# Spectral filter of a four-layer network: DRAM transpositions loaded chunk by chunk behind their stores

## What was changed

A row chunk n now takes the rows n, n + 7, n + 14, ... A chunk's store writes DRAM in the order (part, row, column); a load brings one chunk's rows, for all columns of one of three tiles, to eight partitions per part. Two of the tiles are `xn` and `x_cols`, which hold nothing here; the third is a single `colin`. The loads of chunk n - 1 follow the store of chunk n. The row loads go likewise chunk by chunk into `xn`, behind the stores of `colout`; the last are split between SyncE and ScalarE. `xn` loses its row of ones, which GpSimd writes again between layers 2 and 3. The counts of warming products change.

```diff
-SPREAD_WAIT, TURN_WAIT = 25, 14
+SPREAD_WAIT, TURN_WAIT, REST_WAIT, ROWS_WAIT = 25, 10, 8, 3
...
-        colin = [sb(f"colin{i}", [128, NB2, HF]) for i in range(R)]
-
+        colin = sb("colin", [128, W - 2 * SHARE, HF])
+        shared = [tile[:, 0:SHARE * HF].rearrange("p (f h) -> p f h", h=HF) for tile in (s.xn, s.x_cols_tile)]
+        columns = [(shared[0], 0, SHARE), (shared[1], SHARE, SHARE), (colin, 2 * SHARE, W - 2 * SHARE)]
...
+        def store_columns(eng, n):
+            dram = s.turn_dram[0]
+            for part in range(2):
+                dst = bass.AP(dram.tensor, dram.offset + (part * W + n * NB2) * W * HF,
+                              [(HF, W), (W * HF, NB2), (1, HF)])
+                eng.dma_start(dst, rowf[n % R][part * RI:part * RI + W, :, :]).then_inc(rowf_stored[n % R], 16)
+
+        def load_columns(eng, n, r):
+            dram = s.turn_dram[0]
+            tile, first, count = columns[r]
+            for part in range(2):
+                a = tile[part * RI + n:part * RI + n + 1, 0:count, :].rearrange("p f h -> p (f h)")
+                src = bass.AP(dram.tensor, dram.offset + ((part * W + n * NB2) * W + first) * HF,
+                              [(W * HF, NB2), (1, count * HF)])
+                eng.dma_start(bass.AP(a.tensor, a.offset, [(NC2 * a.ap[0][0], NB2), *a.ap[1:]]), src).then_inc(
+                    columns_loaded[r], 16)
+
+        def load_rows(eng, n, part):
+            dram = s.turn_dram[1]
+            for parity in range(2):
+                src = bass.AP(dram.tensor, dram.offset + ((part * RI + parity) * KHP + FIRST[n]) * C,
+                              [(C, KEPT[n]), (2 * KHP * C, W // 2), (1, C)])
+                at = part * RI + parity * KHP + FIRST[n]
+                eng.dma_start(s.rowin[at:at + KEPT[n], :, :], src).then_inc(s.rows_moved, 16)
...
                 for n in range(NC2):
...
+                    for i in range(3):
+                        moved(sp, ("dft1", n, i))
+                    store_columns(sp, n)
+                    if n == 0:
+                        sp.wait_ge(gaps_clear, len(columns))
+                    else:
+                        sp.wait_ge(rowf_stored[(n - 1) % R], 32 * ((n - 1) // R + 1))
+                        for r in range(len(columns)):
+                            load_columns(sp, n - 1, r)
+                sp.wait_ge(rowf_stored[(NC2 - 1) % R], 32 * ((NC2 - 1) // R + 1))
+                for r in range(2):
+                    load_columns(sp, NC2 - 1, r)
+                full(sp, ("dft2", SHARE // NB2 - 1, 3))
+                for n in range(NC2):
+                    sp.wait_ge(colout_stored[n % R], 16 * (n // R + 1))
+                    load_rows(sp, n, 0)
                     if n + 1 < NC2:
...
+                        load_rows(sp, n, 1)
...
-                            w = twice[0:C + 1, n * NB2 + 2 * i + e, :]
+                            w = twice[0:C + 1, (2 * i + e) * NC2 + n, :]
...
-                        if n == 0 and i < 2:
-                            pe.wait_ge(turn_first, 32)
-                        else:
-                            pe.wait_ge(colin_loaded[n % R], 32 * (n // R + 1))
+                        if i == 0 and n in HOME_FROM:
+                            pe.wait_ge(columns_loaded[HOME_FROM.index(n)], 32 * NC2)
...
                 down(NC2 - 1)
+                take(pe, "rest")
+                stay_warm(nc, s, ps("rest"), REST_WAIT)
...
+                act.wait_ge(rowf_stored[(NC2 - 1) % R], 32 * ((NC2 - 1) // R + 1))
+                load_columns(act, NC2 - 1, 2)
...
-                for i in range(R):
-                    act.wait_ge(colout_stored[i], 16 * ((NC2 - i + R - 1) // R))
-                act.wait_ge(padded, 16)
-                for n in range(NC2):
-                    load_rows(act, n)
+                act.wait_ge(colout_stored[(NC2 - 1) % R], 16 * ((NC2 - 1) // R + 1))
+                load_rows(act, NC2 - 1, 1)
...
+                    if n == NCH:
+
+                        full(pool, ("inv2", NCH - 1))
+                        pool.wait_ge(hq_pool, NCH)
+                        nc.gpsimd.memset(s.xn[C:C + 1, :], 1.0).then_inc(ones_back, 1)
+                        pool.wait_ge(ones_back, 1)
...
+                    if n == 0:
+                        stay_warm(nc, s, ps(("inv2", n)), ROWS_WAIT)
+                        pe.wait_ge(s.rows_moved, 64 * NC2)
                     for e in range(NB2 // 2):
-                        if n == 0 and e == 0:
-                            stay_warm(nc, s, ps(("inv2", n)), TURN_WAIT)
-                            pe.wait_ge(s.rows_first, 32)
-                        if e == (NB2 // 4 if n == 0 else 0):
-                            pe.wait_ge(s.rows_loaded[n], 32)
```

More of the change, by code:

```diff
@@ L71 @@
             for n in range(1, NC2)]
+SHARE = 2 * NB2
+HOME_FROM = [0, 2, 4]
 HALVES = [[f for f in chunk if f < KH] for chunk in SPECTRA]
@@ L1402, in filter_products @@
         keys += (spec[n + 1] if n + 1 < NC2 else []) + back[n] + ([("down", n - 1)] if n else [])
-    keys += [("down", NC2 - 1)]
+    keys += [("down", NC2 - 1), "rest"]
     return keys
@@ L1429, in filter_layer @@
         mirrored = [sb(f"mirrored{i}", [128, 2, HF]) for i in range(R)]
-        gaps_clear, impulse, padded = sem("gaps_clear"), sem("impulse"), sem("padded")
-        turn_first = sem("turn_first")
+        gaps_clear, impulse = sem("gaps_clear"), sem("impulse")
         rowf_stored = [sem(f"rowf_stored{i}") for i in range(R)]
-        colin_loaded = [sem(f"colin_loaded{i}") for i in range(R)]
+        columns_loaded = [sem(f"columns_loaded{r}") for r in range(len(columns))]
         colout_stored = [sem(f"colout_stored{i}") for i in range(R)]
-        local = [gaps_clear, impulse, padded, turn_first, *rowf_stored, *colin_loaded, *colout_stored]
@@ L1438, in load_columns @@
[L1438 to L1456, removed]
+        local = [gaps_clear, impulse, *rowf_stored, *columns_loaded, *colout_stored]
@@ L1460, in _ @@
             def _(pool):
-                for i in range(R):
-                    nc.gpsimd.memset(colin[i][:], 0.0).then_inc(gaps_clear, 1)
-                pool.wait_ge(gaps_clear, R)
+                for r, (tile, _, _) in enumerate(columns):
+                    nc.gpsimd.memset(tile[:, :, :], 0.0).then_inc(gaps_clear, 1)
+                    pool.wait_ge(gaps_clear, r + 1)
             @block.sync
             def _(sp):
-                sp.wait_ge(gaps_clear, R)
-                sp.dma_start(s.turn_dram[1][:, KH:KHP, :], colin[0][:, 0:KHP - KH, 0:C]).then_inc(padded, 16)
@@ L1469, in _ @@
                 for n in range(NC2):
-                    if n + 1 < NC2:
[L1471 to L1474, removed]
-                    else:
[L1476 to L1480, removed]
@@ L1481, in _ @@
-                for i in range(R):
-                    sp.wait_ge(rowf_stored[i], 16 * ((NC2 - i + R - 1) // R + (2 if i == (NC2 - 1) % R else 0)))
-                sp.wait_ge(padded, 16)
-                for n in range(NC2):
-                    if n >= R:
-                        full(sp, ("dft2", n - R, 3))
-                    load_columns(sp, n)
+                    for i in range(3):
[7 more added lines that the diff above has]
+                            load_columns(sp, n - 1, r)
@@ L1521, in dft2 @@
                             stay_warm(nc, s, ps(key), TURN_WAIT)
-                        if n == 0 and i < 2:
-                            pe.wait_ge(turn_first, 32)
-                        else:
-                            pe.wait_ge(colin_loaded[n % R], 32 * (n // R + 1))
+                        if i == 0 and n in HOME_FROM:
+                            pe.wait_ge(columns_loaded[HOME_FROM.index(n)], 32 * NC2)
                         for e in range(2):
                             f = n * NB2 + 2 * i + e
+                            tile, first, _ = columns[min(f // SHARE, 2)]
                             last = nc.tensor.matmul(ps(key)[:, e * HF:(e + 1) * HF], k["m2"][:, f * 128:(f + 1) * 128],
-                                                    colin[n % R][:, 2 * i + e, :], start=True, stop=True)
+                                                    tile[:, f - first, :], start=True, stop=True)
                         last.then_inc(filled(key), 1)
@@ L1577, in _ @@
                         if n >= R and i == 0:
-                            act.wait_ge(rowf_stored[n % R], 16 * (n // R))
+                            act.wait_ge(rowf_stored[n % R], 32 * (n // R))
                         nc.scalar.activation(rowf[n % R][:].rearrange("p n h -> p (n h)")[
@@ L1717, in late_layers @@
         hq_pool, hq_act, hq_dve = sem("hq_pool"), sem("hq_act"), sem("hq_dve")
+        ones_back = sem("ones_back")
         gram, gram_k = sb("gram", [C + 1, C + 1]), sb("gram_k", [C + 1, C])
         kv, kvw, allw = sb("kv", [C, C]), sb("kvw", [C, C]), sb("allw", [C + 1, C])
-        local = [act1_ready, lifted, added, hq_pool, hq_act, hq_dve, s.rows_first, *s.rows_loaded]
```

(23 more changed lines are left out.)

## The computation

```python
t = _to_tokens(x)                                   # (B, 3136, 96)
# _L2_attn_ref(_ln_t(t)):
h = jnp.einsum('bnc,hc->bnh', x, w1)                # 96 -> 192
h = jax.nn.relu(_bn(h, ...))
X = jnp.fft.fft(h, axis=1, norm='ortho')            # over the 3136 tokens
xr = jax.nn.relu(X.real * rd - X.imag * idg + rb)
xi = jax.nn.relu(X.imag * rd + X.real * idg + ib)
y = jnp.fft.ifft(xr + 1j * xi, axis=1, norm='ortho').real
o = jnp.einsum('bnh,ch->bnc', y, w2)                # 192 -> 96
t = t + _bn(o, ...)
t = t + _L2_ffn_ref(_ln_t(t), ...)
```

## Where the time went without the edit

| | before |
|---|---|
| time, median of 3 | 551.32 us |
| time of the profiled execution | 548.75 us |
| span of its slowest core (core 3) | 547.0 us |
| spans of all cores | 539.8 to 547.0 us |
| TensorE busy | 478.0 us (87%) |
| VectorE busy | 288.8 us (53%) |
| ScalarE busy | 159.4 us (29%) |
| GpSimd busy | 52.8 us (10%) |
| DMA | 49.19 MB, 33479 packets |

### One profiled run, no edit

The page is one execution under the profiler, slowest core; times in us unless marked ns, Lnnn a source line. Parts: engine busy times, 40 slices in busy tenths (PEclk is TensorE's granted clock), DMA queues, the critical chain, the costliest instruction groups (busy, mean ns, idle before and its releaser), DMA issues. The chain is left out here.

```text
span 547.0 us, 7415 instructions; the slowest of 8 cores (539.8 to 547.0 us)
## 1 busy us (share of the span) xinstructions
PE 478.0 (87%) x2813; PEld 366.1 (67%) x2813; DVE 288.8 (53%) x600; ACT 159.4 (29%) x320; POOL 52.8 (10%) x41
## 2 busy tenths in 40 slices
PE   2899989999999877598999997999799549889993
PEld 1488778767889644147887766775799437676661
DVE  3698799656864351632224256540343005994667
ACT  4420212310202121145111133232122202982475
POOL 6200430000000000060300001000000000210011
PEclk9999998999999989697587997999999859999568
DMA  8800001702253542147920610235763130000002
GB/s 228 276 2 1 0 0 27 204 26 86 60 170 111 144 132 65 50 118 212 323 109 1 148 30 11 116 128 199 159 138 80 59 87 0 2 1 1 0 14 77
DMA packets 33479, 49.19 MB, mean 90 GB/s; under 512 B 6164, under 2 KB 29124, under 8 KB 32516
## 3 DMA queue, kind: packets, MB, share of 16 engines
q1 hardware_dynamic: 28596, 45.92, 29.0%
q10 hardware_dynamic: 4848, 2.80, 1.9%
HBM read 30.39 MB, written 18.32 MB: 89 GB/s over the span
## 5 line engine op out<-in xcount | busy, mean ns | idle before, releaser
L512 PE MATMUL psum<-stream_high,wconv_high 128*98 128x392 f32 (+1 forms) x248 | 81.5, 329 | 0.0
L512 PE MATMUL psum<-stream_high,wconv_low 128*98 128x392 f32 (+1 forms) x248 | 80.4, 324 | 0.0
L512 PE MATMUL psum<-stream_low,wconv_high 128*98 128x392 f32 (+1 forms) x248 | 80.4, 324 | 0.0
L160 PE MATMUL psum<-small_consts 128*128 128x320 f32 x162 | 53.5, 482 | 24.5 <-PEq L2115 14.1
L160 PEld LDWEIGHTS psum<-small_consts 128*128 128x128 f32 x162 | 33.0, 212 | 38.8 <-issue 19.5
L512 PEld LDWEIGHTS psum<-stream_high,wconv_high 128*98 128x98 f32 x248 | 41.8, 169 | 6.1 <-issue 2.2
L553 PE MATMUL psum<-band,vt 112*32 112x336 f32 (+6 forms) x312 | 40.4, 644 | 5.9 <-DMA band<-image 5.9
L512 PEld LDWEIGHTS psum<-stream_low,wconv_high 128*98 128x98 f32 x248 | 41.9, 169 | 3.9
L512 PEld LDWEIGHTS psum<-stream_high,wconv_low 128*98 128x98 f32 x248 | 41.6, 168 | 4.1
L553 PEld LDWEIGHTS psum<-band,vt 112*32 112x32 f32 x312 | 22.1, 129 | 23.5 <-issue 19.8
L1751 POOL CAST hq<-act 128x448 fp8e5<-128x448 f16 x14 | 10.3, 736 | 191.2 <-DVE act L1956 180.3
(11 more groups left out here) (265 smaller groups left out, 847.1 us busy)
## 6 DMA issues: line engine op xcount, KB each, us to landing
band<-image SPq DMA_DIRECT2D x30, 224.0 KB, 3.8
image<-prob SPq DMA_DIRECT2D x12, 392.0 KB, 4.3
turn<-rowf SPq DMA_DIRECT2D x6, 768.0 KB, 3.3
colin<-turn SPq DMA_DIRECT2D x12, 336.0 KB
m<-m_in SPq DMA_DIRECT2D x1, 3584.0 KB, 20.3
band<-image SPq DMA_DIRECT2D x12, 176.0 KB, 3.6
ma<-ma_in SPq DMA_DIRECT2D x1, 1856.0 KB, 25.3
band<-taps_in SPq DMA_DIRECT2D x1, 1372.0 KB, 12.9
```

The costliest lines, as they stand in the source:

```text
L160: nc.tensor.matmul(out[:, 0:WARM_COLS], s.k["ident"][:, :], s.small_consts[:, 0:WARM_COLS], start=True, stop=True)
L512: last = nc.tensor.matmul(ps(key)[0:2 * TAPS, 0:2 * pairs * QV], wconv[w][:, first:first + 2 * TAPS], rows if pairs == QC else rows[:, :, ...
```

## Forecast, written ahead of the run

TensorE was taken to set the pace where the change acts, stopped by both turns through DRAM. From 551.3 us, 17 came off at the second turn and 3 were added at the first: 537 us, range 529 to 546.

## Timing with the edit

The edit cost 1.5% of the run time.

| | before | after |
|---|---|---|
| time, median | 550.88 us (4 runs) | 558.94 us (4 runs) |
| ratio | | 1.0147, interval 1.012 to 1.0173 |
| time of the profiled execution | 548.75 us | 559.92 us |
| span of its slowest core | 547.0 us (core 3) | 558.1 us (core 5) |
| mean span of the eight cores | 543.2 us | 548.2 us |

The account below looks back on a forecast made before the run.

Parts of the forecast that it names:

- the second turn: Wait between last product and first back transform: first back transform near 438 instead of 455.2 us, 17 us less.
- So I let the first turn lose 3 us: Turn between row and column products: chunks carrying 688 KB of store and as much load, at 265 GB/s, cost 3 us.
- The rival with eight DMA engines: Row stage: eight engines per load need 6.7 against 5.18 us a chunk, some 9 us back, about 543; worth 0.4.
- The column stage: Products on columns: all loads but the last seventh lie beneath the row products, which takes up to 3 us off.
- The strongest way to slower: Stores and loads block each other 14 us at first turn, four-partition row loads 6 at second, half clock: about 554.

## Review

### Why the prediction was wrong

The forecast was 537 us, from 17 us gained at the second turn (rows, between `down` and `inv2`) and 3 lost at the first (columns, between `dft1` and `dft2`); the time is 558.9.

**The main cause.** The column turn through DRAM costs 20.8 us more in its new form: with it put back and the row turn left changed, the kernel takes 538.1 us, 2.1% under the 550.4 of before, and not 558.9. By the means over the cores the spans of these two kernels differ by 18.3 us, and 16.9 of it is the wait between the last row product and the first column product, which the new form grew from 8.4 to 25.2 us. In the late layers four cores of eight, and not one, had a long stretch at the lower clock (92.3 us in place of 89.5); no run ties that to the column turn. Behind each chunk of row products SyncE has to issue two stores and six loads, and that alone takes 6.95 us on the slowest core (6.7 in the mean): 2 x 0.5, then 1.64 + 1.50 for the loads right behind the stores, then 4 x 0.60, and 0.4 between them. TensorE makes a chunk in 5.18. After seven chunks the last store goes out 13 us late, and the six loads of the chunk before stand ahead of those that TensorE waits for. With half the bytes in every load SyncE still needed 6.87 us a chunk and the wait was 21.5 us; with half of the loads moved to ScalarE's queue it was 18.3; with both, 13.3. What holds the last 5 us above the 8.4 of before is open.

**The step that failed** is "So I let the first turn lose 3 us". It weighed bytes (265 GB/s needed) and busy shares of the DMA engines and never the issue time of the queue that had to start all this (SyncE's), though the rows before had a price for it: 16 row loads took 10.40 us of ScalarE's queue, 0.65 each. Eight DMAs a chunk at that price are 5.2 us, already all of the 5.18 that a chunk has, before any wait. The rest could not be read from the rows before: at the undisturbed 0.5 and 0.60 us a chunk would have needed 5.0 us and just fitted, and it is the two loads at 1.5 to 1.6 us behind each chunk's stores that make it 6.95. Half the bytes in the loads left these at 3.1 us together, and on ScalarE's queue, which holds none of these stores, loads of over 1 us appeared as well; their cause is open. It also left out that each chunk's loads queue behind the next chunk's store, so that all lag comes out at the end.

**The rival with eight DMA engines** (a load of eight partitions is served by eight engines, which costs 9 us: about 543 us) had its count of engines right, and bytes are the second limit, not the first. After the last store, when only column loads are under way, at most eight or nine packets run at once, exactly eight for 4.0 of 6.2 us. Halving the bytes is worth 5.0 us once the issue is split over two queues, and 3.7 while one queue issues all. That these bytes cost by the eight engines is argued from sizes: with the issue split and all bytes moved the stores came every 6.0 us, against 3.6 us of loads (four rows at 0.47 us and two at 0.84 for each of eight engines) and about 2.6 of stores (896 pieces at 0.04 us over fourteen at once), 6.2 in all. No run moved the same bytes over more engines without making the partitions adjacent. That a load of eight partitions gets eight engines is what the Trainium skill, "DMA: Bandwidth & Descriptors", section "Why a DMA increments its semaphore by 16 and not by 1", states; the trace agrees, with eight at once. The Trainium skill, in the section "Issuing engines are not separate DMA queues" of the same page, calls the issue time "usually small relative to the DMA itself"; here it was the larger of the two, 6.95 us a chunk against the 6.2 added up above.

**The second turn** was right in mechanism: the serial issue of 16 loads is gone, and on the slowest core the warming at a fallen clock too (it had slowed ten of the 28 warming products, half of their time and not half of their number, as the forecast read it). The term was mis-sized: 17 us forecast, 13.0 measured (24.3 to 11.3). The last row store was taken to land in 1.95 us as before; with row loads of four partitions under way beside it, the first load behind it was issued 4.3 us after it on the slowest core (451.36 to 455.64), and the loads landed 2.1 us after the warming products had ended.

**The column stage**, from the first column product on, lost its waits for column loads: 47.6 to 45.8 us, of the up to 3 us that the forecast gave.

**The late layers** were not in the sum. They took 92.3 us in place of 89.8. A GpSimd memset of one row holds a VectorE instruction of 0.33 us for 2.87 us, and half of the cores run them with a long stretch of TensorE's clock down (95.9 to 98.0 us at a mean granted clock of 0.80 to 0.83, against 87.1 to 88.2 at 0.95 to 0.98). Before, seven of the eight cores had such a stretch (88.2 to 91.8 us at 0.84 to 0.90), so no more cores are hit, but those that are take at least 4 us longer. Of that the memset explains a part: beside the old column turn and without such a stretch the stage took 84.7 and 85.0 us without it and 87.2 at the least with it. The rest is open. Replacing the memset alone, beside the old column turn, changed the time by nothing that can be resolved (538.1 and 537.6 us): more cores then ran with the clock down.

The means add up: +16.8 - 1.8 - 13.0 + 2.5 = +4.5, and with a row stage that starts 0.7 us later and is 0.2 shorter +5.0, by which the mean span grew (543.2 to 548.2). The measured time rose by 8, as it goes by the slowest core, and three of the four cores with slow late layers also had the longest first turns (26.9 to 28.4 us).

**The strongest way to slower** named stores and loads that hold each other up by 14 us at the first turn and row loads that lose 6 at the second, 554 us in all. The first half came near in size (16.8 us), and in part in kind: loads were issued slower behind stores, though what this filled up was a queue's issue time. The second half did not come, as the second turn gained 13.0 us. Slower had been given 4 chances in 100.

### What to carry to other kernels

Before a bulk transfer is cut into chunks and hidden behind compute, add up the issue time of its DMAs on the queue that issues them, per chunk, and set it against the chunk's compute; hidden work that is slower than what hides it comes out whole at the end, in front of the piece that is waited for. Take the price of an issue with the other DMAs in flight, as it is not a constant (0.60 us or 1.5 here for the same load). Here the same idea paid at the turn whose chunks left room (four loads, 1.5 us of SyncE's queue in a chunk of 6.1 us) and lost at the one with eight DMAs, 6.95 us in a chunk of 5.18. Take the two halves of such a change apart before judging it: one was worth -12 us, the other +21.

### What the runs showed of the hardware

- A load of 0.60 us of issue took 1.5 to 1.6 when it stood behind a store of 448 pieces of 768 bytes, and this was so for the first two loads behind two such stores, also when the loads had half their bytes. With the loads split over two queues it befell ScalarE's too, whose queue held no such store (8 of 21 over 1 us).
- Loads of 12,288-byte rows ran at 0.47 us a row with eight partitions seven apart, at 1.43 us with sixteen adjacent ones, and at 1.81 us with eight adjacent ones (one core of that run, exactly eight packets at once).
- A GpSimd memset of one partition (3,136 elements, 2.87 us) held a VectorE tensor_scalar on f16 in SBUF for 2.87 us in place of 0.33. The Trainium skill, "SBUF — State Buffer", section "Who interferes with whom", has GpSimd share a pair of ports with VectorE in its two-port modes, which whoever issues first holds for the whole instruction; the trace agrees, as VectorE started 0.14 us after the memset and ended 0.14 us after it.
- Where the clock falls in the late layers differs from core to core in one execution: 84.7 to 91.8 us for the same instructions before the change, at a mean granted clock of 0.97 to 0.84.
